# Grouped attention: weighing the values in three one-pass products of high and low parts, with TensorE's order changed

## What was changed

The turned probabilities and the values are each held as a high part (rounded to float32r) and a low part (the rest). ScalarE makes the high parts and VectorE the low ones. Weighing a head becomes 7 times `matmul_parts`, that is 21 one-pass instructions. TensorE's order in a step becomes: scores of the next head, transposes of this head, weighing of the preceding head. Values are loaded by key-value head (128 x 7 x 128) into two small buffers, and split into parts at heads 11, 13 and 15 of the group before and head 2 of their own. ScalarE's exponential comes ahead of its decay. The parts of the first group are made ahead of the stage. To make room, the query bias is loaded into the accumulator's memory, and one buffer of squares is reused.

The parts inside the grouped stage:

```diff
@@ -1408,9 +1408,18 @@
         core.grouped_mask_landed[b], 16)
 
 
-def load_grouped_values(core, sp, values, b, g):
-    sp.dma_start(values[:, :, :], core.grouped_values[bass.ds(g * PER, PER)].rearrange("k p n -> p k n")).then_inc(
-        core.grouped_values_landed[b], 16)
+def load_grouped_values(core, sp, values, g, kh):
+    sp.dma_start(values[:, kh % 2], core.grouped_values[bass.ds(g * PER, PER)].rearrange("k p n -> p k n")[
+        :, :, kh * P:(kh + 1) * P]).then_inc(core.grouped_values_landed[kh % 2], 16)
+
+
+def value_high(nc, values, value_parts, kh):
+    return nc.scalar.copy(short(value_parts[:, 0, kh]), values[:, kh % 2])
+
+
+def value_low(nc, values, value_parts, kh):
+    return nc.vector.tensor_tensor(short(value_parts[:, 1, kh]), values[:, kh % 2], value_parts[:, 0, kh],
+                                   ALU.subtract)
 
 
 def over_groups(step):
@@ -1449,17 +1458,23 @@
         @block.sync
         def _(sp):
             after(sp, *ready)
-            def next_loads(b, g):
+            def next_values(g, kh):
+
+                sp.wait_ge(c.sem("values_low"), g * KVH + kh - 1)
+                load_grouped_values(core, sp, values, g, kh)
+
+            def next_keys(b, g):
 
                 sp.wait_ge(c.sem("scores_ready"), (g - 1) * HEADS)
                 load_grouped_keys(core, sp, keysT[b], b, g)
                 sp.wait_ge(c.sem("scores_masked"), (g - 1) * HEADS + 2)
                 load_grouped_mask(core, sp, mask[b], b, g)
-                sp.wait_ge(c.sem("out_ready"), (g - 1) * HEADS)
-                load_grouped_values(core, sp, values[b], b, g)
-
-            for g in range(2, GROUPS):
-                next_loads(g % 2, g)
+
+            for g in range(1, GROUPS):
+                for kh in range(KVH):
+                    next_values(g, kh)
+                if g + 1 < GROUPS:
+                    next_keys((g + 1) % 2, g + 1)
 
         @block.tensor
         def _(pe):
@@ -1476,24 +1491,21 @@
                 last.then_inc(c.sem("scores_ready"), 1)
 
             def weigh(b, h, g):
-                if h == 0:
-                    pe.wait_ge(core.grouped_values_landed[b], (g - b) * 8 + 16)
-                pe.wait_ge(c.sem("probsT_head_ready"), g * HEADS + (h + 2))
-                pe.wait_ge(c.sem("probsT_tail_ready"), g * HEADS + (h + 2))
+                kh = h // 4
+                if h % 4 == 0:
+                    pe.wait_ge(c.sem("values_low"), g * KVH + (kh + 1))
+                pe.wait_ge(c.sem("probsT_low"), g * 2 * HEADS + (2 * h + 4))
 
                 pe.wait_ge(c.sem("out_added"), g * HEADS + (h + 1))
-                kh = h // 4
                 for k in range(PER):
-                    last = nc.tensor.matmul(ps[6 + h % 2][:, 0:P], probsT[h % 2][:, k, :],
-                                            values[b][:, k, kh * P:(kh + 1) * P], start=(k == 0),
-                                            stop=(k == PER - 1))
+                    last = matmul_parts(nc, ps[6 + h % 2][:, 0:P], [probsT[h % 2][:, s, k, :] for s in range(2)],
+                                        [value_parts[:, s, kh, k, :] for s in range(2)], k == 0, k == PER - 1)
                 last.then_inc(c.sem("out_ready"), 1)
 
             def transpose_probs(h, g):
                 pe.wait_ge(c.sem("probs_ready"), g * HEADS + (h + 1))
 
-                pe.wait_ge(c.sem("probsT_head_ready"), g * HEADS + (h + 1))
-                pe.wait_ge(c.sem("probsT_tail_ready"), g * HEADS + (h + 1))
+                pe.wait_ge(c.sem("probsT_low"), g * 2 * HEADS + (2 * h + 2))
                 flat = probs[h % 2][:, :, :].rearrange("p a n -> p (a n)")
                 for k in range(PER):
                     last = nc.tensor.transpose(ps[4 + k // 4][:, (k % 4) * P:(k % 4 + 1) * P],
@@ -1504,9 +1516,9 @@
                 for h in range(HEADS):
                     if not (final(g) and h == HEADS - 1):
                         score(*following(b, h, g))
+                    transpose_probs(h, g)
                     if not (first(g) and h == 0):
                         weigh(*before(b, h, g))
-                    transpose_probs(h, g)
 
             score(0, 0, 0)
             over_groups(step)
@@ -1533,21 +1545,30 @@
                                                in1=neg[1 - b][:, h:h + 1], op0=ALU.mult, op1=ALU.min).then_inc(
                     c.sem("max_ready"), 1)
 
-            def copy_head(h, g):
-                dve.wait_ge(c.sem("probs_transposed"), g * HEADS + (h + 3))
-
-                wait_count(dve, c.sem("out_ready"), g * HEADS + (h - 1))
-                nc.vector.tensor_copy(probsT[h % 2][:, 0:4, :].rearrange("p k t -> p (k t)"), ps[4]).then_inc(
-                    c.sem("probsT_head_ready"), 1)
+            def low(h, g, i):
+                dve.wait_ge(c.sem("probsT_high"), g * 2 * HEADS + (2 * h + i + 1))
+                at = slice(4 * i, 4 + (PER - 4) * i)
+                nc.vector.tensor_tensor(short(probsT[h % 2][:, 1, at, :]), ps[4 + i].rearrange(
+                    "p (k t) -> p k t", t=P)[:, 0:at.stop - at.start, :], probsT[h % 2][:, 0, at, :],
+                    ALU.subtract).then_inc(c.sem("probsT_low"), 1)
+
+            def lows(h, g):
+                for i in range(2):
+                    low(h, g, i)
+
+            def split_values(g, kh):
+                dve.wait_ge(c.sem("values_high"), g * KVH + (kh + 1))
+                value_low(nc, values, value_parts, kh).then_inc(c.sem("values_low"), 1)
 
             def add_out(b, h, g):
                 dve.wait_ge(c.sem("out_ready"), g * HEADS + (h + 1))
+                dve.wait_ge(c.sem("decays_ready"), g * HEADS + (h + 1))
                 nc.vector.scalar_tensor_tensor(out=acc[:, h, :], in0=acc[:, h, :], scalar=decay[b][:, h:h + 1],
                                                in1=ps[6 + h % 2][:, 0:P], op0=ALU.mult,
                                                op1=ALU.add).then_inc(c.sem("out_added"), 1)
 
             def add_total(b, g):
-                dve.wait_ge(c.sem("probs_ready"), g * HEADS + HEADS)
+                dve.wait_ge(c.sem("decays_ready"), g * HEADS + HEADS)
                 nc.vector.tensor_tensor(total, total, decay[b][:, :], ALU.mult).then_inc(c.sem("totalled"), 1)
                 dve.wait_ge(c.sem("totalled"), g * 2 + 1)
                 nc.vector.tensor_tensor(total, total, part[b][:, :], ALU.add).then_inc(c.sem("totalled"), 1)
@@ -1555,26 +1576,28 @@
 
             def step(b, g):
                 for h in range(HEADS):
-                    if not (first(g) and h == 0):
-                        copy_head(*before(b, h, g)[1:])
                     if not (final(g) and h == HEADS - 1):
                         mask_scores(*following(b, h, g))
+                    lows(h, g)
                     if not (first(g) and h == 0):
                         add_out(*before(b, h, g))
+                    if h == 3 and not first(g):
+                        add_total(1 - b, g - 1)
+                    if h in (11, 13, 15) and not final(g):
+                        split_values(g + 1, (h - 11) // 2)
                     if h == 2 and not first(g):
-                        add_total(1 - b, g - 1)
+                        split_values(g, 3)
 
             dve.sem_inc(c.sem("scores_masked"), 2)
             dve.sem_inc(c.sem("probs_transposed"), 2)
             dve.sem_inc(c.sem("out_added"), 2)
-            dve.sem_inc(c.sem("probsT_head_ready"), 1)
-            dve.sem_inc(c.sem("probsT_tail_ready"), 1)
+            dve.sem_inc(c.sem("probsT_low"), 2)
+            dve.sem_inc(c.sem("values_low"), KVH)
             nc.vector.memset(neg[1][:, :], 3e38)
             nc.vector.memset(total, 0.0).then_inc(c.sem("cleared"), 1)
             dve.wait_ge(c.sem("cleared"), 1)
             mask_scores(0, 0, 0)
             over_groups(step)
-            copy_head(HEADS - 1, GROUPS - 1)
             add_out(1, HEADS - 1, GROUPS - 1)
             add_total(1, GROUPS - 1)
 
@@ -1583,30 +1606,41 @@
             after(act, *ready)
             def exp_scores(b, h, g):
                 act.wait_ge(c.sem("max_ready"), g * HEADS + (h + 1))
-
-                nc.scalar.activation(decay[b][:, h:h + 1], neg[1 - b][:, h:h + 1], ACT.Exp, scale=-1.0,
-                                     bias=neg[b][:, h:h + 1])
                 flat = probs[h % 2][:, :, :].rearrange("p a n -> p (a n)")
                 nc.scalar.activation(flat, flat, ACT.Exp, bias=neg[b][:, h:h + 1],
                                      accum_out=part[b][:, h:h + 1]).then_inc(c.sem("probs_ready"), 1)
 
-            def copy_tail(h, g):
+                nc.scalar.activation(decay[b][:, h:h + 1], neg[1 - b][:, h:h + 1], ACT.Exp, scale=-1.0,
+                                     bias=neg[b][:, h:h + 1]).then_inc(c.sem("decays_ready"), 1)
+
+            def highs(h, g):
                 act.wait_ge(c.sem("probs_transposed"), g * HEADS + (h + 3))
 
                 wait_count(act, c.sem("out_ready"), g * HEADS + (h - 1))
```

(72 more changed lines are left out.)

## What the kernel has to compute

```python
scores = jnp.einsum('bhsd,bhed->bhse', q, k) * scale
scores = scores + attention_mask[:, None, :, :]
probs = jax.nn.softmax(scores.astype(jnp.float32), axis=-1).astype(q.dtype)
out = jnp.einsum('bhse,bhed->bhsd', probs, v)
out = out.transpose(0, 2, 1, 3).reshape(b, s, NH * HD)
return out @ Wo
```

## Baseline

| what | value |
|---|---|
| median of 3 runs | 3277.52 us |
| profiled execution's own time / its span | 3279.72 us / 3277.9 us |
| mean granted TensorE clock | 0.968 of full speed |
| PE busy / weight loads | 94% / 78% of the span |
| VectorE / ScalarE / GpSimd busy | 62% / 48% / 25% of the span |
| first to last start of the mask operation (L1526, x224) | 1686.4 to 2488.2 us |
| a weighing matmul (L1487), mean duration | 276 ns, x3136 |
| a one-pass matmul over 256 columns (L2049), mean duration | 296 ns |
| copies of the turned probabilities: VectorE (L1540) / ScalarE (L1597) | 692 / 457 ns |
| exponential of a head (L1590), 896 columns | 1028 ns |

### Profiler output for the unedited kernel

The page is one execution under the profiler, slowest core; times in us unless marked ns, Lnnn a source line. Parts: engine busy times, 40 slices in busy tenths (PEclk is TensorE's granted clock), DMA queues, the critical chain, the costliest instruction groups (busy, mean ns, idle before and its releaser), DMA issues. The chain is left out here.

```text
span 3277.9 us, 60588 instructions
## 1 busy us (share of the span) xinstructions
PE 3078.8 (94%) x21945; PEld 2545.5 (78%) x21945; DVE 2029.3 (62%) x3298; ACT 1559.4 (48%) x2797; POOL 823.5 (25%) x322
## 2 busy tenths in 40 slices
PE   6999999998699999999879999999998789999988
PEld 5888888877387787877559999999997368888744
DVE  3677677672287877878646666666664355555241
ACT  3455455442243444434224444444442279999422
POOL 2787787780033333333200000000000000000000
PEclk8999999999799999999889999999999889999999
DMA  6555555544565655656562313132212577777653
GB/s 229 186 208 182 185 209 182 186 171 160 185 178 174 193 172 174 189 173 190 154 240 85 136 74 147 74 124 97 84 64 89 183 173 188 186 187 187 197 191 132
DMA packets 231454, 534.12 MB, mean 163 GB/s; under 512 B 25294, under 2 KB 75740, under 8 KB 216604
## 3 DMA queue, kind: packets, MB, share of 16 engines
q1 hardware_dynamic: 231324, 532.40, 51.2%
HBM read 376.29 MB, written 156.01 MB: 162 GB/s over the span
## 5 line engine op out<-in xcount | busy, mean ns | idle before, releaser
L827 POOL TENSOR_TENSOR rnorm<-sumsq,minus_half 128x32 f32<-128x32 f32 (+1 forms) x196 | 675.4, 3457 | 192.3 <-DVE sumsq L875 181.9
L91 PE MATMUL banks<-w,col_parts 128*128 128x512 f32 x1568 | 612.7, 391 | 0.0
L93 PE MATMUL banks<-w,col_parts 128*128 128x512 f32 x1568 | 610.5, 389 | 0.0
L92 PE MATMUL banks<-w,col_parts 128*128 128x512 f32 x1568 | 610.2, 389 | 0.0
L265 POOL TENSOR_TENSOR norm_rstd<-norm_spread,minus_half 128x1 f32<-128x1 f32 x15 | 8.3, 555 | 1694.2 <-DVE norm_spread L245 1622.7
L2119 ACT ACTIVATE probs<-banks 128x1024 f32<-128x1024 f32 x392 | 400.2, 1026 | 22.8 <-PE banks L2049 3.1
L1487 PEld LDWEIGHTS banks<-values,probsT 128*128 128x128 f32 x3136 | 370.7, 192 | 29.0 <-issue 5.0
L1487 PE MATMUL banks<-values,probsT 128*128 128x128 f32 x3136 | 388.5, 276 | 2.2 <-DVE probsT L1540 1.8
L2098 DVE CAST keysT<-turned 64x2048 fp32r<-64x2048 f32 x196 | 239.3, 1221 | 176.6 <-PE banks L2063 173.5
L1526 DVE CUSTOM_DVE_ANT_0 probs<-banks,mask 128x896 f32<-128x896 f32 x224 | 244.6, 1092 | 166.6 <-PE banks L93 164.2
L93 PEld LDWEIGHTS banks<-w,col_parts 128*128 128x128 f32 x1568 | 294.3, 188 | 61.5
(11 more groups left out here) (388 smaller groups left out, 4925.1 us busy)
## 6 DMA issues: line engine op xcount, KB each, us to landing
weight_ring<-in_weights SPq DMA_DIRECT2D x98, 1024.0 KB, 4.9
cols<-in_ctxT_chunks SPq DMA_DIRECT2D x196, 256.0 KB, 3.2
rows<-in_ctx_rows SPq DMA_DIRECT2D x196, 256.0 KB, 3.1
narrow_keys<-turned SPq DMA_DIRECT2D x98, 512.0 KB, 2.9
grouped_keys<-turned SPq DMA_DIRECT2D x392, 128.0 KB, 2.1
keysT<-grouped_keys SPq DMA_DIRECT2D x14, 3584.0 KB, 11.9
turned<-narrow_keys SPq DMA_DIRECT2D x196, 256.0 KB, 4.0
narrow_values<-values SPq DMA_DIRECT2D x98, 272.0 KB, 2.1
```

The lines of the kernel that those rows point to most:

```text
L91: nc.tensor.matmul(out, short(sh), short(mh), start=start, stop=False)
L92: nc.tensor.matmul(out, short(sh), short(ml), start=False, stop=False)
L93: return nc.tensor.matmul(out, short(sl), short(mh), start=False, stop=stop)
L827: nc.gpsimd.tensor_tensor(rnorm[p][:, :], sumsq[p][:, :], core.minus_half[:, 0:heads], ALU.pow).then_inc(c.sem("rnorm_ready"), 1)
```

## Measured

New time over old: 1.0568, so slower.

The changed kernel takes 3464.41 us (median of 4 runs, 3462.49 to 3465.54) against 3277.73 us of the kernel before on the same chip: a ratio of 1.0568, with a 95% interval of 1.055 to 1.0586. It is slower by 187 us.

What follows compares the result with a forecast made beforehand. The prediction took TensorE, full in the grouped stage, as the bound: 3277.5 us before, plus 174 us for weighing, plus 8 us for splitting the first values, gave 3460 us, range 3300 to 3530.

Steps and rivals of the forecast that it cites:

- What bounds the stage: Grouped stage: TensorE, busy 99.82 of 100 us, sets its end at 3.58 us a head; VectorE and ScalarE have room.
- What a one-pass product costs: Weighing of a head: each of 21 one-pass instructions takes 0.111 us, spaced by its 128-column weight load, not its stream.
- these rows: Profile rows of float32 matmuls alternating over 128 and 16 columns, read as loading weights about every 0.11 us.
- The sum inside the stage: Grouped stage: weighing grows from 1.55 to 2.33 us, 0.78 us a head, 174 us over 224 heads.
- What hides: Grouped stage: with 4.4 us heads, a group's four value splits, about 1 us on each of two engines, stay hidden.
- The term that was mis-sized: Ahead of the grouped stage: splitting the first values adds an estimated 8 us.
- The rival: Weighing: weights load in half the time, spacing about 0.060 us, 65 us saved, 3221 us; chance 0.12 of being faster.

## Afterwards

### Why the prediction came out right, with one term mis-sized

**What bounds the stage.** The prediction took TensorE for the bound, because it was busy 99.8 of 100 us, and priced the change by the number of TensorE instructions a head: 27 before, 34 after. The trace after bears this out: TensorE is busy 100 of 100 us, and a head went from 3.58 to 4.34 us. With the high and low copies, the value splits and the new order left in and only the 21 one-pass products put back to plain float32 (14 instructions), the kernel took 3314.37 us, so 150 of the 187 us that the change costs went away with these seven instructions a head. It is less than 7 x 0.112 us a head, or 176 us, mostly because the shorter heads no longer hid the value splits.

**What a one-pass product costs.** The prediction gave each new instruction the 0.111 us of a plain float32 one, although it streams for half as long, since products over 16 and 128 columns earlier in the kernel had stood equally far apart. It called these rows alternating; in the trace eight products over 128 columns are followed by eight over 16, and those over 16 stand 0.111 to 0.112 us apart by themselves (but for the first, at 0.031 us), which supports the step even better. Measured for the new products: 0.112 us. That the load of the stationary columns is the reason is shown: streaming 64 instead of 128 columns, with half of each head's output left out, left the spacing at 0.113 us and the kernel at 3466.01 us, while loading 64 instead of 128 stationary columns, with half of the queries left out, brought 0.059 us and 3285.0 us (one execution each). The Trainium skill, "TensorE: Matmul & The Clock Gate", section "LDWEIGHTS (loading the stationary operand)", makes a load's time proportional to its columns, columns / 1.2 in ns, or 107 and 53 ns for 128 and 64; the spacings in the traces, 112 and 59 ns, lie 5 and 6 ns above these. The Trainium skill, same page, section "Back-to-back issue gap", gives about 81 ns for a sustained load and product at 128 columns; this trace shows 0.112 us for float32r, and the measurement decides.

**The sum inside the stage.** 0.78 us times 224 heads was put at 174 us. A usual head did grow by 0.785 us (3.572 to 4.357 us in the median), but from the first to the last masking the stage grew by only 167.1 us. The prediction took every head of the kernel before for a usual one. In fact its first head, at a granted clock of 0.55, took 2.8 us longer, and the heads at the starts of the groups 2.5 us in all; the changed kernel, at 1.00 from its first head on, has neither.

**What hides.** The prediction said that with heads of 4.4 us the value splits would stay hidden: TensorE waits 1.4 us for exponentials in the whole stage. That the new order gains nothing where TensorE is full fits too, though the order was never changed alone: with the plain products put back in the new order, a usual head took 3.58 us, as before the change (3.57). The whole stage, though, took 818.4 us against 801.8 before, and TensorE waited 12.6 us for exponentials, nearly always two heads after a value split. So the splits are hidden only because the weighing became so long.

**The term that was mis-sized: the preparation.** The prediction put the splitting of the first values at 8 us, without saying from what. The preparation grew by 15.1 us. The loads were the missing piece: the third part of the values waits for a free buffer and then lands 10 us after its issue, 1.3 us behind the last of four weight units of 1 MB that were issued ahead of it and landed 2.5 us apart; ScalarE is idle for 10.3 us. The smaller sum inside the stage (by 7 us) and this larger term (by 7 us) cancel, and another 3.4 us appear ahead of the change without an explanation. That the total of 3460 us came within 4 us of 3464 is partly luck.

**The rival.** The prediction's way to a faster kernel was a load in half the time, a spacing of 0.060 us and 3221 us. Half the load (64 stationary columns) did bring that spacing, but 3285.0 us, not 3221. The stage took 788.7 us, 13 less than before the change instead of 65, as TensorE waited 39.6 us for exponentials, and the first mask came 19 us later than before (1705.7 against 1686.4 us), not 8. So the rival had its price wrong as well: with loads this cheap the design came out no faster than the kernel before, at 3277.5 us.

**The main cause.** Weighing with three one-pass products replaces 14 TensorE instructions a head by 21 that each cost the 0.11 us of a 128-column weight load, on an engine that is busy all the time. That is 0.785 us a head and most of the 187 us: the stage grew by 167 us, and the longer preparation gives 15 us more.

### What to carry to other kernels

Before a product is split into passes, compare the stream of one pass with the load of its stationary side: here a pass over 448 columns costs about 0.21 us, but one over 128 or 64 columns costs the same 0.11 us, so at 128 columns three one-pass instructions cost more than the two of a plain float32 product, which stand 0.11 us apart as well. Over 512 columns it is the other way round: there the trace of the kernel before has plain float32 instructions 0.429 us apart and one-pass ones 0.227 us, so three passes (0.68 us) cost less than two plain instructions (0.86 us). Where streams are 128 columns or fewer, count the instructions with a full stationary load. Whether the copies are hidden depends on how long a head takes after the change, so work it out for that time. A load that waits for a free buffer just ahead of a stage may do better if large weight loads that aren't urgent are issued behind it; that was not tried here.

### What the runs showed of the hardware that was not expected

Halving the stationary columns gave nearly the whole factor of two in the spacing, 0.112 to 0.059 us, with the one-pass stream still over 128 columns, and halving the streamed columns gave nothing (0.113 us). So in these products load and stream overlap almost entirely: the stream of one hides behind the load of the next. The lengths that the trace lists followed the load, not the stream: a product over 128 columns is listed with 0.28 us when its load is 128 columns wide and 0.22 us when it is 64, and one over 64 columns with a 128-column load is listed with 0.28 us as well.
